# Self attention with projections inside its steps and diagonals written at eviction, and expert sums in four accumulator copies

## The edit

It has two parts that act in different stages. In self attention, the bias of q and k and the choice of a head's partitions are done in the eviction of the product from PSUM, by scale and bias per partition, straight into `qdiag`, which now holds a column group of four tiles; the first group is shared with VectorE.

```diff
-            for i in range(2, NT):
-                q_tile(i, i % 2)
...
+                for h in range(QH):
+                    a.activation(qdiag[n % 2][:, c, h, :], ps[:, bank, :], ACT.Identity,
+                                 bias=bqh[:, c, h:h + 1], scale=head[:, h:h + 1]).then_inc(qk_ev, 1)
```

The projections of column groups 1 to 3 move into the steps of self attention: one chunk (of k or q) and one value tile in each. ScalarE evicts the values; the bias of v goes, through the output projection, into that of the output. TensorE's step:

```diff
-            tiles(pe, self_step, 1, 1)
...
+            for i in range(-3, NT):
+                self_step(i, i % 2)
```

```diff
-AC = 2
-HALVES = ((0, 10, 10), (10, 14, 16))
+AC = 4
+HALVES = ((0, 8, 8), (8, 12, 16))
...
-                before = (q - AC) % XS
-                wait(pool, added[before], n * 16 if q < AC else n * 16 + 16)
+                if last and q >= 2:
+                    pool.wait_ge(added[q - 2], n * 16 + 16)
+                else:
+                    wait(pool, added[q], n * 16)
```

```diff
+            for q in range(2, XS):
+                sp.wait_ge(added[q], last * 16)
+            for c in range(GROUP):
+                copies_in(1, c * GROUP, (c + 1) * GROUP, ac_early[c])
             for q in range(XS):
                 sp.wait_ge(added[q], last * 16 + 16)
...
+            for i in range(NT):
+                if i % GROUP == 0:
+                    ve.wait_ge(ac_early[i // GROUP], 32)
+                v.tensor_tensor(accl[1][:, 0, i, :], accl[1][:, 0, i, :], accl[1][:, 1, i, :], ALU.add).then_inc(f_pair, 1)
...
-                if h:
-                    ve.wait_ge(f_out, FM)
```

More of the change, by code:

```diff
@@ L138, in decoder @@
         reg_qk = sb("reg_qk", [P, 2 * KC * T])
-        qT = reg_qk[:, 0:KC * T].rearrange("p (c t) -> p c t", c=KC)
         kT = reg_qk[:, KC * T:].rearrange("p (c t) -> p c t", c=KC)
@@ L147, in decoder @@
         NQ = 2 * KC * 8 * P
-        NQD = 2 * KC * QH * P
         reg_q = sb("reg_q", [P, NQ + 2 * KC * P])
-        qdiag = reg_q[:, 0:NQD].rearrange("p (r c h t) -> p r c h t", r=2, c=KC, h=QH)
+        qdiag = [a[:, 0:NQ].rearrange("p (c h t) -> p c h t", c=KC, h=QH) for a in (reg_qk, reg_q)]
         at = [0]
@@ L261, in decoder @@
         added = [sem(f"added{q}") for q in range(XS)]
[L262 to L266, removed]
+        ac_in, ac_early, stored = [sem(f"ac_in{c}") for c in range(len(READS))], [sem(f"ac_early{c}") for c in range(GROUP)], sem("stored")
+        f_pair, ac_set, f_sum, f_steps, f_aggr, f_newton, f_stat, f_out, f_outd = (
+            sem(n) for n in ("f_pair", "ac_set", "f_sum", "f_steps", "f_aggr", "f_newton", "f_stat", "f_out", "f_outd"))
+        N_PADS = 1 + 4
         RA_N, RB_N, XN_N = 5, 3, 3
@@ L304, in columns_in, with rows_of @@
                 sp.dma_start(xT_sb[:, :, cols512], xT[:, :, cols512]).then_inc(l_xT[n], 16)
+            sp.dma_start(wk_sb[:], wkT).then_inc(l_wk, 16)
+            columns_in(0)
             sp.dma_start(wq_sb[:], wqT).then_inc(l_wq, 16)
-            columns_in(0)
-            sp.dma_start(wk_sb[:], wkT).then_inc(l_wk, 16)
             sp.dma_start(bq_sb[:], bq).then_inc(l_bqk, 16)
             sp.dma_start(bk_sb[:], bk).then_inc(l_bqk, 16)
-            for n in range(1, T // N512):
-                columns_in(n)
[L313 to L318, removed]
+            def rows_of(n):
+                sp.dma_start(x_sb[:, n * GROUP:(n + 1) * GROUP, 0:D], x[:, n * GROUP:(n + 1) * GROUP, :]).then_inc(l_x[n], 16)
+            sp.dma_start(wv_sb[:], wvT).then_inc(l_wv, 16)
+            sp.dma_start(sl_sb[:], slopes.to_broadcast([P, H])).then_inc(l_sl, 16)
+            columns_in(1)
+            sp.dma_start(wo_sb[:], woT).then_inc(l_wo, 16)
+            sp.dma_start(bv_sb[:], bv).then_inc(l_wo, 16)
+            sp.dma_start(bo_sb[:], bo.to_broadcast([P, D])).then_inc(l_wo, 16)
+            rows_of(0)
+            for n in range(2, T // N512):
+                columns_in(n)
             for q in range(2):
                 sp.dma_start(ctx_st[q * S:(q + 1) * S, :], ctx).then_inc(l_ctx, 16)
+            for n in range(1, T // N512):
+                rows_of(n)
             sp.dma_start(gw_sb[:], gwT).then_inc(l_late, 16)
@@ L401, in _, with copies_in @@
             last = last_group(sp)
+            def copies_in(part, lo, hi, signal):
+                for a in range(2):
+                    copy = 2 * part + a
+                    rows = slice(copy * (T + P) + lo * P, copy * (T + P) + hi * P)
+                    sp.dma_start(accl[part][:, a, lo:hi, :], acc_d[rows, :].rearrange("(i p) d -> p i d", p=P)).then_inc(signal, 16)
+            for q in range(2, XS):
+                sp.wait_ge(added[q], last * 16)
+            for c in range(GROUP):
+                copies_in(1, c * GROUP, (c + 1) * GROUP, ac_early[c])
             for q in range(XS):
@@ L405, in _ @@
             for c, (lo, hi) in enumerate(READS):
-                for copy in range(AC):
-                    rows = slice(copy * (T + P) + lo * P, copy * (T + P) + hi * P)
-                    sp.dma_start(accl[:, copy, lo:hi, :], acc_d[rows, :].rearrange("(i p) d -> p i d", p=P)).then_inc(ac_in[c], 16)
+                copies_in(0, lo, hi, ac_in[c])
             for pair in range(NT // 2 - 1):
-                sp.wait_ge(f_out, 2 * pair + 2)
+                if 2 * pair < HALVES[1][1]:
+                    sp.wait_ge(f_out, 2 * pair + 2)
+                else:
+                    sp.wait_ge(f_outd, 2 * pair + 2 - HALVES[1][1])
                 sp.dma_start(out[:, 2 * pair:2 * pair + 2, :], outr[:, 2 * pair:2 * pair + 2, :]).then_inc(stored, 16)
@@ L441, in _, with context_values @@
             g.memset(xval[:], 0.0).then_inc(c_pool, 1)
[L442 to L452, removed]
             def norm(n):
                 pool.wait_ge(ln_stat, n + 1)
[L458 to L461, removed]
+                newton_steps(g, Steps(pool, ln_steps, n, NEWTON_STEPS, pool_waited), lmv[:], lrs[:], ltmp[:], False)
                 pool.sem_inc(ln_rs, 1)
+            def context_values(part):
+                q, half = divmod(part, 2)
+                p, b = slice(q * S, (q + 1) * S), slice(half * (B // 2), (half + 1) * (B // 2))
+                g.tensor_copy(xval[p, b, :, q, 0:XD],
+                              ctx_st[p, half * (B * S // 2):(half + 1) * (B * S // 2)].rearrange("p (b k d) -> p b k d", b=B // 2, k=KV)).then_inc(xinit, 1)
+            pool.wait_ge(c_pool, 4)
+            for q in range(2):
+                g.memset(xval[q * S:(q + 1) * S, :, :, q, XD:XD + 1], 1.0).then_inc(c_pool, 1)
+            pool.wait_ge(c_pool, 6)
             for i in range(NT):
                 norm(i)
+                if i == 1:
+                    pool.wait_ge(l_ctx, 32)
+                if i % 2 and i < 8:
+                    context_values(i // 2)
+                    pool.wait_ge(xinit, 2 + i // 2 + 1)
+                if i == 8:
+                    pool.wait_ge(xinit, 6)
+                    g.memset(wring[:, 0:XK], 0.0).then_inc(xz[0], 1)
             def step(i):
@@ L500, in add_block, with group @@
                     in_=y_sb[:, q, :], in_offset=None, compute_op=ALU.add).then_inc(added[q], 16)
-            def group(n):
+            def group(n, last=False):
                 for q in range(XS):
-                    add_block(n, q)
+                    add_block(n, q, last)
             group(0)
@@ L508, in _ @@
             groups(pool, last, group)
-            group(last)
+            group(last, last=True)
         @block.scalar
@@ L514, in _, with qk_in, v_in, pad_rows @@
             a = nc.scalar
[L515 to L522, removed]
-            def self_step(i, r):
[L526 to L532, removed]
+            def qk_in(n, m, bank):
+                c = m % KC
+                sc.wait_ge(qk_mm, 4 * n + m + 1)
+                if m < KC:
+                    a.activation(kT[:, c, n * N512:(n + 1) * N512], ps[:, bank, :], ACT.Identity,
+                                 bias=bk_sb[:, c:c + 1]).then_inc(qk_ev, 1)
+                    return
+                wait(sc, sc_mm, GROUP * (n - 1))
+                for h in range(QH):
+                    a.activation(qdiag[n % 2][:, c, h, :], ps[:, bank, :], ACT.Identity,
+                                 bias=bqh[:, c, h:h + 1], scale=head[:, h:h + 1]).then_inc(qk_ev, 1)
+            def v_in(j, bank):
+                sc.wait_ge(v_mm, j + 1)
+                for b in range(2):
+                    p = slice(b * S, (b + 1) * S)
+                    a.activation(v_sb[p, j, :, b, 0:HD], ps[p, bank, 0:D].rearrange("p (h e) -> p h e", h=H),
+                                 ACT.Copy).then_inc(v_ev, 1)
+            pad_at = rows_d[0:NE * REGION, :].rearrange("(e r) d -> r e d", r=REGION)[0:P]
+            def pad_rows(part):
+                e = slice(part * (NE // 4), (part + 1) * (NE // 4))
+                sc.dma_start(pad_at[:, e, :], pad[:].unsqueeze(1).to_broadcast([P, NE // 4, ROW])).then_inc(pads, 16)
+            def self_step(i, r):
                 if there(i, 1):
@@ L539, in self_step @@
                     a.activation(prob[:, 1 - r, :], prob[:, 1 - r, :], ACT.Exp, scale=CAP).then_inc(exped, 1)
[L541 to L545, removed]
```

(198 more changed lines are left out.)

96 lines of the change are left out of this document (35 added, 61 removed).

## What the kernel has to compute

```python
scores = einsum('bhsd,bhtd->bhst', q, k)             # 16 heads of 16
scores = (scores + slopes * rel) / sqrt(16)
scores = 30.0 * tanh(scores / 30.0)
probs = softmax(where(causal, scores, -inf))
x = layernorm(x + (probs @ v) @ Wo.T + bo)
x = layernorm(x + cross_attention(x, ctx))           # 32 query heads, 8 key heads
comb = top 6 of softmax(x @ gate_w.T), 64 experts, renormalized
routed = sum over experts of comb * (silu(g) * u) @ w_down.T
x = layernorm(x + routed + shared(x))
```

## Where the time went without the edit

| what | value |
|---|---|
| median of 3 runs | 810.89 us (809.44 to 816.67) |
| the profiled execution, and its span | 815.63 us, 813.9 us |
| busy: PE, DVE, ACT, POOL | 693.1, 509.6, 266.4, 394.7 us |
| granted TensorE clock, 60 to 100 us; 100 to 150 us | 0.67; 0.70 of full speed |
| granted clock and DMA share, 500 to 600 us | 1.00; 0.82 |
| means, 20 to 150 us: projection chunk's matmul 128x512; value tile's 128x256 | 592; 379 ns |
| scores, values and output projection of one tile in the chain of waits, 97 to 105 us | 1.96, 1.86, 2.00 us |
| ScalarE's eviction of transposed context; residual; statistics (128x256) | 385; 424; 427 ns |
| idle of POOL before its scatter-adds, for the one before | 94.9 us, 40 times |
| last scatter-add lands; ScalarE evicts the first ten tiles of the result | 782.1 us; 801.65 to 806.33 us |

### Profiler output for the unedited kernel

One profiled execution on the slowest core, in us unless ns is written; L12 is line 12 of the kernel. 1 busy time (PEld: TensorE's weight loads), 2 busy tenths in 40 slices (PEclk: granted clock), 3 DMA queues, 4 the chain that ended last, 5 costly groups with the idle time before them and its releaser, 6 DMA issues.

```text
span 813.9 us, 17563 instructions
## 1 busy us (share of the span) xinstructions
PE 693.1 (85%) x4580; PEld 463.4 (57%) x4581; DVE 509.6 (63%) x1648; ACT 266.4 (33%) x535; POOL 394.7 (49%) x507
## 2 busy tenths in 40 slices
PE   6967778658899999988899999889988999999744
PEld 3535545425655766654666666666666666666533
DVE  5556666658978888856466556555556566566415
ACT  1224334325546565642122222222222222222103
POOL 2301444522577666677146555455545465555420
PEclk9996666869979999999999999999999999999878
DMA  8704444000122222343388887888878888888474
GB/s 281 229 13 130 131 130 131 13 13 20 57 89 94 78 98 97 123 148 136 87 206 207 178 203 188 187 196 182 198 181 194 177 189 184 173 208 176 68 171 164
DMA packets 94459, 116.60 MB, mean 143 GB/s; under 512 B 13008, under 2 KB 74544, under 8 KB 94256
## 3 DMA queue, kind: packets, MB, share of 16 engines
q1 hardware_dynamic: 43072, 57.16, 22.1%
q0 software_dynamic: 23616, 30.69, 20.5%
q10 hardware_dynamic: 27696, 27.85, 12.8%
HBM read 67.27 MB, written 46.28 MB: 140 GB/s over the span
## 4 chain that ended last, share of the span: by engine, by line
DMA 42%; PE 33%; DVE 9%; issue 6%; SPq 5%; POOL 3%; ACT 2%; POOLq 0%; DVEq 0%; ACTq 0%
DMA acc_d<-reg_q,toks 38%; PE ps L776 5%; SPq L339 4%; PE ps L668 4%; PE ps L765 3%; PE ps L745 3%; PE ps L785 3%; PE ps L754 3%; PE ps L900 2%; DMA reg_q<-reg_qk 2%; PE ps L696 2%; PE ps L919 1%; PE ps L678 1%; DVE xmax L1051 1%; DVE reg_v L1053 1%
## 5 line engine op out<-in xcount | busy, mean ns | idle before, releaser
L498 POOL DMA_INDIRECT acc_d<-reg_q,toks x132 | 205.2, 1554 | 189.1 <-DMA acc_d<-reg_q,toks 94.9
L900 PE MATMUL ps<-wring,reg_q 128*128 x528 | 180.5, 465 | 1.7 <-DVE reg_q L1212 1.7
L919 PE MATMUL ps<-wring,reg_q 88*128 x528 | 136.8, 381 | 0.6 <-ACT reg_q L625 0.6
L919 PEld LDWEIGHTS ps<-wring,reg_q 88*128 88x128 f32 x528 | 100.2, 191 | 37.3 <-issue 4.7
L480 POOL DMA_INDIRECT rows_d<-x_sb,slot x96 | 93.6, 975 | 37.9 <-issue 26.2
L900 PEld LDWEIGHTS ps<-wring,reg_q 128*128 128x128 f32 x528 | 91.1, 193 | 30.4 <-issue 2.9
L625 ACT ACTIVATE reg_q<-ps 88x256 f32<-88x256 f32 x132 | 50.2, 380 | 165.2 <-PE ps L910 118.0
L1212 DVE COPY reg_q<-ps 128x256 f32<-128x256 f32 x132 | 56.1, 425 | 51.9 <-PE ps L890 47.1
L629 ACT ACTIVATE reg_q<-ps 128x176 f32<-128x176 f32 x132 | 41.9, 318 | 135.0 <-PE ps L900 135.0
L910 PE MATMUL ps<-ident,reg_q 128*88 128x128 f32 x264 | 55.8, 293 | 29.8 <-DVE reg_q L1222 24.3
L1242 DVE TENSOR_SCALAR reg_q<-ps,wcol 128x256 f32<-128x256 f32 x132 | 63.7, 483 | 26.6 <-PE ps L919 25.8
(11 more groups left out here) (195 smaller groups left out, 1046.8 us busy)
## 6 DMA issues: line engine op xcount, KB each, us to landing
wring<-in_wgu SPq DMA_DIRECT2D x64, 352.0 KB
reg_q<-rows_d ACTq DMA_DIRECT2D x134, 136.0 KB, 2.5
wring<-in_wdn SPq DMA_DIRECT2D x64, 176.0 KB
rows_d<-pad ACTq DMA_DIRECT2D x4, 2176.0 KB, 8.5
acc_d<-pad SPq DMA_DIRECT2D x18, 128.0 KB, 4.8
acc_d<-reg_q,toks POOLq DMA_INDIRECT x132, 4.8
xT_sb<-in_xT SPq DMA_DIRECT2D x4, 512.0 KB, 6.7
x_sb<-in_x SPq DMA_DIRECT2D x1, 2048.0 KB, 10.9
```

What stands on the lines that cost most here:

```text
L498: g.indirect_dma_start(out=acc_d[:, :], out_offset=bass.IndirectOffsetOnAxis(ap=toks[:, q:q + 1], axis=0), in_=y_sb[:, q, :], in_offset=No ...
L900: last = mm(ps[:, 2 + r, 0:2 * F], xgT[:, r, c * P:(c + 1) * P], wring[:, bass.ds(w_slot * W_SLOT + c * 2 * F, 2 * F)], start=(c == 0), st ...
L919: last = mm(ps[:, 6 + r, 0:D], actT[0:FH, r, c * P:(c + 1) * P], wring[0:FH, bass.ds(slots[0] * W_SLOT + WGU + c * D, D)], start=(c == 0), ...
```

## Expected

It took self attention as bound by queued diagonal copies and the experts' loop by two scatter-adds in flight. 811 - 36 - 26 - 2 = 747 us, said as 752 us for unseen waits, range 732 to 775 us.

## On the chip

The kernel now needs 5.5% less time.

The changed kernel takes 766.58 us (median of 4 runs, 763.70 to 769.91) where the kernel before took 810.16 us beside it: a ratio of 0.945, 95% interval 0.9384 to 0.9516. The profiled executions are 767.37 us (span 765.6 us) and 815.63 us (span 813.9 us). Of the experiments' profiles, two come from slower executions than their kernel's median, by 10 us with late reads and by 6.6 us with two scatter-adds in flight.

A forecast was written before the change was run, and what follows sets the result against it.

The forecast's parts named there:

- 2.66 us, 26 us less: Experts' loop: four copies remove the wait for scatter-adds, so a block takes 2.66 us instead of 2.86 us, 26 us less.
- four scatter-adds stretch each other: Experts' loop, way to slower: loop no shorter than 2.9 us per block; with half-clock steps, 835 us; slower by over 1%: 0.03.
- The forecast said 36 us: Self attention: diagonals written at eviction and projections spread over the steps save about 36 us.
- 136 us up to cross attention: Self attention: 30 us ahead, twelve steps of 6.5 us, four of 5.5 us and 6 us behind make 136 us.
- the diagonals' copies bound each tile at 10.4 us: Self attention before: 8 queued copies per tile bind it; two tiles between 111.72 and 132.56 us, 10.4 us each.
- 30 us ahead of the steps: Self attention: the work before the first of the sixteen steps takes 30 us.
- Twelve steps of 6.5 us and four of 5.5 us: Self attention: step times, with a merged step needing about 6 us of TensorE at full clock and VectorE's loop as long.
- hid the reading of two copies behind the last group: End: the early copies' 4 MB are read during the last group, their sums hidden behind the other reads.
- gained 2 us: End: VectorE no longer waits for ScalarE before its second statistics, 2 us less.
- the 5 us that had been added for unseen waits: Whole kernel: allowance for waits not seen, raising the sum of 747 us to 752 us.

## Afterwards

### Why the prediction was right in size, and where it was wrong

The forecast was 752 us with a range of 732 to 775; 766.58 us lies inside, and of the 58 to 59 us forecast 43.6 us came. The measured outcome has two main causes, each shown by undoing it alone. In the experts' loop, four accumulator copies let four scatter-adds be in flight: with the wait for the second last addition put back, and all else as changed, the kernel took 792.8 us instead of 766.6 us. In self attention, the projections of three of the four column groups are hidden in the tiles' steps: with them run ahead of the steps again, cross attention started at 185.2 us instead of 147.3 us, and the kernel took 802.0 us in its one execution.

**The experts' loop: right.** The forecast took 2.86 us per block, bound by scatter-adds of which two were in flight, down to 2.66 us, 26 us less. From the first to the last scaled block 131 intervals took 349.4 us, 2.67 us each, where they had taken 374.8 us; from the first product to the last scaled block the loop gained 24.1 us. TensorE was busy for all of the 100 us from 400 to 500 us. A block's undisturbed period, 2.60 us in the trace before, became the period of the loop, but for its start and its last groups. That the DMA engines were at 0.82 of their time already did not matter; they went to 0.88 and 0.89. Nor did four scatter-adds stretch each other, as had been feared: from issue to landing the median was 4.7 us, and 4.8 us before. The Trainium skill, "DMA: Bandwidth & Descriptors", section "Rules for kernel authors", says why the wait could not simply be dropped: an accumulating DMA reads its destination and writes it later, so another into the same bytes has to wait. No run here tried that.

**Self attention: right direction, wrong reason, and 10 us too much.** The forecast said 36 us; 26.3 us came. Its own sum, 136 us up to cross attention, would have been 37.6 us less than the 173.6 us of before, and cross attention started at 147.3 us. Three of its steps are to be told apart.

- That the diagonals' copies bound each tile at 10.4 us was a misreading. It took the two waits for the copies in the chain of waits, 111.72 and 132.56 us, for two tiles apart. The timeline of the kernel before shows three tiles' scores in the stretch between two such waits (the fourth line starts the next one):

```profile
97.52 1.98 PE L696 MATMUL ps<-reg_q,reg_qk 64*64 64x256 f32 x16 [1.65 <-DMA reg_q<-reg_qk]
...
103.91 1.99 PE L696 MATMUL ps<-reg_q,reg_qk 64*64 64x256 f32 x16
...
109.15 1.09 PE L696 MATMUL ps<-reg_q,reg_qk 64*64 64x256 f32 x16
...
118.40 1.13 PE L696 MATMUL ps<-reg_q,reg_qk 64*64 64x256 f32 x8 [2.74 <-DMA reg_q<-reg_qk]
```

  20.88 us for three tiles are 7.0 us each. With the copies left out, the kernel before started cross attention only 9.2 us earlier, as its layer norms then followed each other every 5.7 us. The forecast's time did not use the 10.4 us, so the misreading spoiled the reason and not the number.
- What the change moved is the start. The values of the first tile begin at 32.3 us instead of 61.6 us, 29.3 us earlier; the forecast's 30 us ahead of the steps was right. From there to cross attention it is 115.0 us, 3 us more than the 112.0 us before: the steps hide the projections, but are not shorter.
- Twelve steps of 6.5 us and four of 5.5 us were the term that missed. Three of the twelve steps with projections run ahead of the first tile's values, so of the sixteen steps nine have projections and seven have none. The nine took 58.5 us, 6.5 us each as forecast. The seven, with less to do, are slower: six of them, between the values of the tenth and of the sixteenth tile, took 44.5 us, 7.4 us each instead of 5.5 us. TensorE's granted clock is 0.68 of full speed over these six, where it was 1.00 over the nine. With matmuls that nobody reads put into these steps the clock stayed at 1.00, the six took 37.2 us, 6.2 us each with the added work in them, and the kernel 757.96 us, 8.6 us less. So the clock accounts for most of what was missed here. The 5.5 us had been worked out for the full clock, whereas these steps, in which TensorE waits for bias, tanh and exponential, ran largely at half: a tile's value products took up to 1.88 us in them and 1.06 us with the clock at 1.00. The kernel before had shown the same with 0.67 to 0.70. The Trainium skill, "TensorE: Matmul & The Clock Gate", section "What's actually happening", says that the clock is set by how busy the engine has been recently, and that the throttled state is the default; the filled steps agree, with a granted clock of 1.00 from 100 to 130 us against 0.67.

**The end: wrong by 4 us.** The forecast hid the reading of two copies behind the last group at no cost and gained 2 us. From landing to end the change gained 1.4 us, but from the last scaled block to the last landing it took 8.4 us instead of 4.6 us, since two scatter-adds beside those reads took 7.1 and 7.3 us to land. With the reads put off until all additions had landed, these 8.4 us became 4.8 us, but the kernel took 773.3 us, because the reading then lay bare at the end.

The terms of the forecast add up to 64 us less, and the profiled spans differ by 48.3 us. Self attention gave 9.7 us less than its term, the loop 1.9 us less and the end 4.4 us less; the stage from cross attention to the experts gave 0.3 us more. Of this distance of 15.7 us the 5 us that had been added for unseen waits covered a third.

### What to carry to other kernels

Before a wait in the chain is divided by a number of tiles, count the instructions of the stage between its occurrences in the timeline: a wait that recurs every 20 us may cover three tiles. A phase that only fills TensorE is best moved into a loop that leaves it waiting: here nine steps with projections in them took 6.5 us each at a granted clock of 1.00, and the emptier ones behind them 7.4 us at 0.68. Steps that leave TensorE waiting should be priced at the clock that such steps show in the trace before. When additions into DRAM limit a loop, as two in flight did here, more copies can take the wait away, but their reads at the end must be priced together with the last additions that they run beside.

### What was not expected of the hardware

Work that nobody reads made the kernel faster by 8.6 us: with extra matmuls in the emptier steps of self attention the granted clock from 100 to 130 us was 1.00 where it had been 0.67. And the first two scatter-adds of the last group took 7.1 and 7.3 us from issue to landing beside 4 MB of reads, and 3.8 us with these reads put off and nothing else changed: the time from the last scaled block to the last landing fell from 8.4 to 4.8 us.
